# Attention: GpSimd adds the probabilities of two key tiles at once, and the query weights are split earlier

### Which function is being tuned?

```python
q = (x @ Wq).reshape(b, n, HEADS, DIM_HEAD).transpose(0, 2, 1, 3)
k = (context @ Wk).reshape(b, m, HEADS, DIM_HEAD).transpose(0, 2, 1, 3)
v = (context @ Wv).reshape(b, m, HEADS, DIM_HEAD).transpose(0, 2, 1, 3)
scores = jnp.einsum('bhnd,bhmd->bhnm', q, k) * scale
attn = jax.nn.softmax(scores, axis=-1)
out = jnp.einsum('bhnm,bhmd->bhnd', attn, v)
return out.transpose(0, 2, 1, 3).reshape(b, n, HIDDEN) @ Wo + bo
```

### What was edited?

In steps 0 to 14 GpSimd adds two neighbouring key tiles with one instruction of 128x2048, into two halves: tiles 2 and 3 to tiles 0 and 1, then 4 and 5, and so on to 10 and 11. Tile 12 is added to the first half, and a last add joins the halves in `accG`. That is 5 adds of 2048 columns and 2 of 1024 where there were 12 of 1024. The ring holds four pairs of tiles and one place for tile 12, there is one `accG` for two, and the last step adds single tiles as before. The split of the query weights into a high and a low part in step 0 moves: ScalarE's half goes ahead of the first step, VectorE's behind the 10th maximum piece instead of the 18th. Some buffers change their place in memory.

```diff
+ALONE = tuple(t for t in range(1, KT) if t not in LAST_V)
+G_PAIRS = KT // 2
+G_ADDS = G_PAIRS + 1
+RING_PAIRS = 4
+LAST_ADD = (STEPS - 1) * G_ADDS + len(ALONE)
...
-        probs = sb("probs", [P, RING, 2 * QC])
-        accG = [sb(f"accG{i}", [P, 2 * QC]) for i in range(2)]
+        probs = sb("probs", [P, 2 * RING_PAIRS + 1, 2 * QC])
+        halves = sb("halves", [P, 2, 2 * QC])
+        accG = sb("accG", [P, 2 * QC])
...
         def place(S, t):
-            return (S * KT + t) % RING
+            if t == KT - 1:
+                return 2 * RING_PAIRS
+            return 2 * ((S * G_PAIRS + t // 2) % RING_PAIRS) + t % 2
...
-            for S in range(STEPS):
+            for S in range(STEPS - 1):
...
-                for n, t in enumerate(t for t in range(1, KT) if t not in shared):
-                    if p == 1 and n == 0 and c > 0:
+                for pair in range(1, G_PAIRS):
+                    if p == 1 and pair == 1 and c > 0:
                         inverse(c - 1)
...
-                    pool.tensor_tensor(total[0:r], so_far[0:r], probs[0:r, place(S, t)], ALU.add).then_inc(g_add, 1)
+                    pool.wait_ge(a_probs, S * KT + 2 * pair + 2)
+                    at_least(pool, g_add, S * G_ADDS + pair - 1)
+                    here = place(S, 2 * pair)
+                    so_far = probs[:, place(S, 0):place(S, 0) + 2] if pair == 1 else halves[:]
+                    pool.tensor_tensor(halves[:], so_far, probs[:, here:here + 2], ALU.add).then_inc(g_add, 1)
+                r = rows_of(KT - 1)
+                pool.wait_ge(a_probs, (S + 1) * KT)
+                pool.wait_ge(g_add, S * G_ADDS + G_PAIRS - 1)
+                pool.tensor_tensor(halves[0:r, 0], halves[0:r, 0], probs[0:r, place(S, KT - 1)], ALU.add).then_inc(g_add, 1)
+                pool.wait_ge(g_add, S * G_ADDS + G_PAIRS)
+                at_least(pool, p_sum, S)
+                pool.tensor_tensor(accG[:], halves[:, 0], halves[:, 1], ALU.add).then_inc(g_add, 1)
...
             def split_high(S):
                 if S == 0:
-                    act.wait_ge(mem["d_ident"], 32)
-                    act.activation(wq_hi[:], wq[:], ACT.Copy).then_inc(a_split, 1)
                     act.wait_ge(mem["a_t"], QT)
...
+            act.wait_ge(mem["d_ident"], 32)
+            act.activation(wq_hi[:], wq[:], ACT.Copy).then_inc(a_split, 1)
             for S in range(STEPS):
...
+            def split_weights():
+                dve.wait_ge(a_split, 1)
+                dve.tensor_tensor(wq_lo[:], wq[:], wq_hi[:].bitcast(F32), ALU.subtract).then_inc(v_split, 1)
+
             def split_low(S):
-                if S == 0:
-                    dve.wait_ge(a_split, 1)
-                    dve.tensor_tensor(wq_lo[:], wq[:], wq_hi[:].bitcast(F32), ALU.subtract).then_inc(v_split, 1)
...
+                        if n == DIVIDE_AFTER[0] and S == 0:
+                            split_weights()
...
-                parts = [accG[S % 2]]
+                parts = [accG if S < STEPS - 1 else halves[:, 0]]
```

More of the change, by code:

```diff
@@ L484 @@
 LAST_V = (3, 5, 7, 9, 11, 12)
-G_ADDS = KT - 1
+ALONE = tuple(t for t in range(1, KT) if t not in LAST_V)
[3 more added lines that the diff above has]
+LAST_ADD = (STEPS - 1) * G_ADDS + len(ALONE)
 RUNS = (range(0, 5), range(5, 9), range(9, KT))
@@ L498 @@
 DIVIDE_AFTER = (10, 10, 16, 18)
-SEEN = {3: 4, 5: 6, 7: 8, 9: 10, 11: 12}
 NORM_AFTER = 8
@@ L502 @@
 SPLIT_AFTER, SPLIT_PIECE = 8, 18
-RING = 8
 def score_products(run):
@@ L561, in attention @@
         M = sb("M", [P, QC], F32R)
-        seed = sb("seed", [P, 2 * QC])
+        seed = mem["seed"]
         maxima_rows = nc.dram_tensor("scratch_maxima", (2, QT * (QC + P)), F32, kind="Internal").ap()
@@ L593, in place, with added @@
         def place(S, t):
-            return (S * KT + t) % RING
+            if t == KT - 1:
+                return 2 * RING_PAIRS
+            return 2 * ((S * G_PAIRS + t // 2) % RING_PAIRS) + t % 2
+        def added(t):
+            return max(t // 2, 1)
         def piece_of(n):
@@ L650, in inverse @@
                 pool.tensor_tensor(shift3[:], nmean3[:], rstd3[:], ALU.mult).then_inc(g_shift3, 1)
-            for S in range(STEPS):
+            for S in range(STEPS - 1):
                 c, p = divmod(S, PAIRS)
-                total = accG[S % 2]
-                shared = LAST_V if S == STEPS - 1 else ()
-                for n, t in enumerate(t for t in range(1, KT) if t not in shared):
-                    if p == 1 and n == 0 and c > 0:
+                for pair in range(1, G_PAIRS):
+                    if p == 1 and pair == 1 and c > 0:
@@ new lines, in gpsimd_part @@
+                pool.wait_ge(g_add, S * G_ADDS + G_PAIRS)
+                at_least(pool, p_sum, S)
+                pool.tensor_tensor(accG[:], halves[:, 0], halves[:, 1], ALU.add).then_inc(g_add, 1)
+            S, total = STEPS - 1, halves[:, 0]
+            for n, t in enumerate(ALONE):
+                pool.wait_ge(a_probs, S * KT + t + 1)
+                pool.wait_ge(g_add, S * G_ADDS + n)
+                so_far = probs[:, place(S, 0)] if n == 0 else total
+                pool.tensor_tensor(total, so_far, probs[:, place(S, t)], ALU.add).then_inc(g_add, 1)
@@ L678, in exp @@
                 act.wait_ge(p_qk, 2 * (g + 1))
[L679 to L687, removed]
+                before, old = (S - 1, t) if t == KT - 1 else divmod(S * 2 * G_PAIRS + t - 2 * RING_PAIRS, 2 * G_PAIRS)
+                if before >= 0:
+                    act.wait_ge(p_pv, before * KT + old + 1)
+                    if before < STEPS - 1:
+                        act.wait_ge(g_add, before * G_ADDS + (G_PAIRS if old == KT - 1 else added(old)))
+                    elif old in LAST_V:
+                        act.wait_ge(v_add, LAST_V.index(old) + 1)
                     else:
-                        act.wait_ge(g_add, before * G_ADDS + max(old, 1))
+                        act.wait_ge(g_add, before * G_ADDS + ALONE.index(max(old, 1)) + 1)
                 act.activation(probs[0:r, place(S, t)], st[g % 2][0:r, :], ACT.Exp, scale=DH ** -0.5).then_inc(a_probs, 1)
@@ L958, in sums @@
                     pe.wait_ge(v_add, len(LAST_V))
-                    pe.wait_ge(g_add, STEPS * G_ADDS - len(LAST_V))
+                    pe.wait_ge(g_add, LAST_ADD)
                     pe.wait_ge(v_o, S * DIVS)
@@ L1158, in attention_read @@
             engine.wait_ge(mem["v_add"], len(LAST_V))
-            engine.wait_ge(mem["g_add"], STEPS * G_ADDS - len(LAST_V))
+            engine.wait_ge(mem["g_add"], LAST_ADD)
         def sync_part(sp):
@@ L1934, in program @@
                                     ("V", [P, KT, HID], F32),
-                                    ("x1T", [P, DK, QC], F32),
                                     ("mxp", [P, 2, TILE_U, len(KC)], F32),
@@ L1945, in program @@
                 mem[name] = nc.alloc_sbuf_tensor_at(name, [P, DK, HID], F32R, offset=start + (n + 1) * part_room)
+            mem["x1T"] = nc.alloc_sbuf_tensor_at("x1T", [P, DK, QC], F32, offset=start + 5 * part_room)
+            mem["seed"] = nc.alloc_sbuf_tensor_at("seed", [P, 2 * QC], F32, offset=start + 6 * part_room)
             mem["v_mask"] = outer.enter_context(nc.semaphore("v_mask"))
```

### What does the profiler show before the change?

How to read it: one execution, slowest core, us unless ns; L and a number is a source line. 1 busy time by engine, 2 the same in 40 slices (tenths; PEclk the granted TensorE clock), 3 DMA queues, 4 the chain that set the end, 5 groups by cost and what they waited for, 6 DMA issues and landing times.

```text
span 853.9 us, 12715 instructions
## 1 busy us (share of the span) xinstructions
PE 829.8 (97%) x4698; PEld 503.1 (59%) x4698; DVE 572.0 (67%) x1154; ACT 427.7 (50%) x579; POOL 566.7 (66%) x366
## 2 busy tenths in 40 slices
PE   8997999999999999999999999999999999999994
PEld 4654645555556555555555555554578798885441
DVE  4798877678657688667687667675776844335553
ACT  3254476556545666544676554666374323423332
POOL 0354299999996999996999996999101063323444
PEclk9999999999999999999999999999999999999998
DMA  8212400100000300000200000105099011574320
GB/s 265 87 49 93 137 20 26 51 2 26 26 1 26 101 1 26 26 1 27 85 15 26 27 1 26 62 14 199 7 305 333 3 59 43 178 265 141 111 77 19
DMA packets 61309, 63.77 MB, mean 75 GB/s; under 512 B 4024, under 2 KB 51904, under 8 KB 61248
## 3 DMA queue, kind: packets, MB, share of 16 engines
q1 hardware_dynamic: 55008, 54.81, 20.3%
q0 software_dynamic: 2688, 6.31, 2.0%
q10 hardware_dynamic: 3552, 1.84, 0.7%
HBM read 44.83 MB, written 19.16 MB: 75 GB/s over the span
## 4 chain that ended last, share of the span: by engine, by line
PE 87%; DVE 9%; issue 1%; ACT 1%; POOL 1%; POOLq 0%; DVEq 0%
PE st L912 21%; PE av L949 21%; PE mx L897 6%; PE bg L1560 5%; PE bu L1560 4%; PE bt L1569 4%; PE bgu L1849 3%; PE misc L966 2%; PE misc L871 2%; PE bank_a L398 2%; PE bank_a L423 2%; PE bgu L1846 1%; PE br L1569 1%; PE mx L981 1%; PE misc L981 1%
## 5 line engine op out<-in xcount | busy, mean ns | idle before, releaser
L668 POOL TENSOR_TENSOR accG<-accG,probs 128x1024 f32<-128x1024 f32 (+1 forms) x170 | 409.1, 2407 | 26.9 <-ACT probs L690 9.7
L690 ACT ACTIVATE probs<-st 128x1024 f32<-128x1024 f32 (+1 forms) x208 | 212.7, 1025 | 128.9 <-PE st L912 124.1
L761 DVE TENSOR_REDUCE mxp<-mx 128x1 f32<-128x512 f32 x285 | 185.7, 683 | 9.6 <-PE mx L897 8.6
L949 PE MATMUL av<-probs,V 128*64 128x512 f32 (+1 forms) x832 | 189.1, 597 | 0.8 <-ACT probs L690 0.8
L897 PE MATMUL mx<-K_hi,Q_hi 64*128 64x512 f32 (+1 forms) x405 | 131.6, 368 | 1.0 <-DVE mxp L758 0.6
L949 PEld LDWEIGHTS av<-probs,V 128*64 128x64 f32 (+1 forms) x832 | 57.8, 136 | 111.3 <-issue 94.0
L912 PE MATMUL st<-Q_hi,K_hi 64*128 64x512 f32 (+1 forms) x416 | 118.0, 453 | 1.3 <-ACT probs L690 1.3
L912 PE MATMUL st<-Q_lo,K_hi 64*128 64x512 f32 (+1 forms) x416 | 112.1, 399 | 0.0
L912 PE MATMUL st<-Q_hi,K_lo 64*128 64x512 f32 (+1 forms) x416 | 108.6, 392 | 0.0
L897 PEld LDWEIGHTS mx<-K_hi,Q_hi 64*128 64x128 f32 x405 | 66.4, 185 | 29.3 <-issue 12.2
L912 PE MATMUL st<-M,ones_r 64*128 64x512 f32 (+1 forms) x288 | 81.0, 395 | 0.0
(11 more groups left out here) (276 smaller groups left out, 1442.7 us busy)
## 6 DMA issues: line engine op xcount, KB each, us to landing
seed<-scratch_maxima SPq DMA_DIRECT2D x16, 512.0 KB, 3.8
w_gate_up<-in_gate_up SPq DMA_DIRECT2D x4, 2048.0 KB, 11.6
w_down<-in_down SPq DMA_DIRECT2D x2, 2048.0 KB, 9.3
scratch_sorted_x<-zero SPq DMA_DIRECT2D x6, 514.0 KB, 7.0
xs<-scratch_sorted_x SPq DMA_DIRECT2D x24, 128.5 KB, 2.4
scratch_base<-zero SPq DMA_DIRECT2D x6, 512.0 KB, 9.9
base<-scratch_base SPq DMA_DIRECT2D x24, 128.0 KB, 2.0
xring<-in_x SPq DMA_DIRECT2D x4, 512.0 KB, 8.8
```

Of the source, the lines that this page charges most:

```text
L668: pool.tensor_tensor(total[0:r], so_far[0:r], probs[0:r, place(S, t)], ALU.add).then_inc(g_add, 1)
L690: act.activation(probs[0:r, place(S, t)], st[g % 2][0:r, :], ACT.Exp, scale=DH ** -0.5).then_inc(a_probs, 1)
L761: dve.tensor_reduce(mxp[:, F % 2, h * QT + i, j:j + 1], bank[:, 0:kn], AX.X, ALU.max).then_inc(v_mx, 1)
L949: mm = pe.matmul(av[h * DH:(h + 1) * DH, :], V[0:r, t, (2 * p + h) * DH:(2 * p + h + 1) * DH], probs[0:r, place(S, t), h * QC:(h + 1) * QC ...
```

### What were the times without the change?

| | before |
|---|---|
| median of 3 runs | 855.91 us (855.76 to 855.93) |
| profiled execution, its own time / span | 855.67 us / 853.9 us |
| PE busy | 829.8 us (97%) |
| VectorE (DVE) busy | 572.0 us (67%) |
| GpSimd (POOL) busy | 566.7 us (66%) |
| ScalarE (ACT) busy | 427.7 us (50%) |
| share of the chain that ended last | PE 87%, DVE 9% |
| granted TensorE clock | 0.993 |

### What was expected?

The prediction took TensorE as the limit in the attention, with GpSimd mattering only through the sums. Its terms, 1.9 + 1.0 - 0.6 = 2.3 us more, gave 858.2 us, range 855.6 to 861.6 us.

### Did it help?

Run time went up by 0.64%.

| | before | changed |
|---|---|---|
| median | 855.85 us (6 runs, 855.75 to 857.26) | 861.04 us (6 runs, 860.01 to 863.77) |
| ratio, with its 95% interval | | 1.0064 (1.0053 to 1.0075) |
| profiled execution, its own time / span | 855.67 / 853.9 us | 863.07 / 861.3 us |

The change makes the kernel 0.64% slower, by 5.2 us in the medians; the profiled execution lies 2.0 us above the median of its runs. The page after shows GpSimd (POOL) with less work (566.7 us before) and VectorE (DVE) with 11 us more, though it has no new instruction.

A forecast was written before the change was run, and what follows sets the result against it.

The forecast's parts named there:

- The earlier split: In step 0, splitting the query weights earlier takes away about the 0.6 us that TensorE waits for VectorE.
- The wait in the last step: In the last step TensorE comes to the sums at 586.85 us; they are ready at 588.7, a wait of 1.9 us.
- The slack in the ordinary steps: GpSimd's sums lose their 2.6 us of slack before TensorE comes; 0.1 us of wait in some ten steps, 1.0 us.
- The size of a pair add: On GpSimd an add of 2048 columns takes an estimated 4.54 us, a pair 4.7 us with its gap.
- The sum of 2.3 us: For the whole kernel: 1.9 + 1.0 - 0.6 = 2.3 us more, 858.2 us.
- The prediction's own way to a time of about 862 us: If a pair add costs two whole adds, each step waits some 0.5 us: about 862 us; no separate chance given.

### Why the change made the kernel slower, and where the prediction fell short

The main cause is GpSimd's pair adds, which cost in two ways. They lock out VectorE's subtractions, and with them TensorE, for longer (about 3.5 us), and they end later in the last step, where TensorE waits 1.9 us and then loses 1.7 us more to a granted clock of 0.51. The earlier split gives 0.6 us back. That makes 6.5 us, and the attention took 513.5 us in the profiles against 507.0; the kernel took 861.04 us against 855.85.

1. **VectorE is locked out for longer (2.55 us in steps 2, 6 and 10, and 1.0 in step 0; not foreseen).** Four steps of sixteen split the queries into two parts with a VectorE subtraction that reads two inputs from SBUF. While GpSimd runs an add that began earlier, this subtraction doesn't advance: alone it takes 1.22 us, in the kernel before, under single adds of 2.4 us, it took 1.5 to 3.4 us, and in the changed one, under pair adds of 4.6 us, 4.5 to 4.7 us. The next maxima come late, and TensorE is held up by 0.85 us in each of steps 2, 6 and 10. With the third pair add of those steps cut to a small rest, the subtraction took 1.22 us, the steps 30.5 us as before the change, and the kernel 858.2 us. VectorE's subtractions with one input in PSUM kept their time (0.68 us) beside the pair adds. The trace shows the lock from both sides: in step 6 of the changed kernel the subtraction ended 1.1 us behind the pair add that was running when it came; in the kernel before it got in between two adds, and the second of them took 3.17 us and not 2.4. The Trainium skill, "SBUF — State Buffer", section "Who interferes with whom", states that a VectorE instruction with two SBUF inputs contends with a GpSimd instruction that reads SBUF, that the port pair they share is an exclusive lock, and that the order of issue decides who blocks. The trace agrees, with these numbers.

2. **The wait in the last step (1.9 us, foreseen) and the slow clock behind it (1.7 us, not foreseen).** The prediction held that the last adds can't start before key tile 9, that they then take 14.3 us, and that TensorE, which has no maxima pieces to do in the last step, would wait 1.9 us for them. It did: its weight loads idled 2.25 us ahead of the sums where 0.36 is usual. What the prediction lacked is what comes after the wait. TensorE had worked only 0.72 us of 2.5, and its granted clock was then 0.51, that is 1.2 GHz of 2.4, for 3.5 us, so that sums and values took 5.28 us and not 3.58. With GpSimd's join of the two halves left out there and the sums taken by TensorE from both halves, the wait went and the clock stayed at 1.00. The last step fell from 30.60 to 27.89 us, the price of four more matmuls, 0.9 us, included, and the kernel took 859.2 us. The two other kernels that kept the wait (the third pair add cut, and pair adds without the earlier split) kept the long last step too, 30.57 and 30.61 us. The Trainium skill, "TensorE: Matmul & The Clock Gate", section "Part 1: The HAM clock gate", gives the same two levels and puts the low one down to idleness; the trace agrees with both.

3. **The slack in the ordinary steps (1.0 us forecast, none measured).** The prediction found GpSimd's sums ready just as TensorE comes for them and allowed 0.1 us of wait in some ten steps. The arithmetic was right: in step 6 the join ended at 301.19 and TensorE's load followed at 301.25, with the usual idle time. But the steps that don't split queries kept their length within 0.06 us. The term was too large.

4. **The size of a pair add (right).** From adds of 256 and 1024 columns (0.778 and 2.409 us) the prediction worked out 4.54 us for 2048. By its own rate of 2.12 ns a column the sum is 4.58, a slip of 0.04 us that decides nothing, and 4.58 was measured, 0.24 us less than two single adds. GpSimd's busy time fell by 17 us, and none of that was on the path.

5. **The earlier split (0.6 us of gain forecast, 0.6 measured, but step 0 became 0.3 us longer).** Alone, on the kernel before, it took 0.8 us off step 0 and 0.9 off the kernel, 854.9 us. With pair adds but without the earlier split, step 0 was 31.18 us long and the kernel took 861.7 us; with it these were 30.54 and 861.04, the second difference within the spread of the runs. So the term was sound. What made step 0 longer than its 30.22 us before is the lock of point 1: pair adds without the earlier split cost it 1.0 us, and in the changed kernel TensorE waits 1.01 us behind the moved subtraction, which took 4.1 us under the first pair add.

The forecast was slower, 858.2 us; the direction was right and 861.04 lies in the range of 855.6 to 861.6. That it does is in part luck. The sum of 2.3 us has two terms that held (1.9 and -0.6) and one that was too large (1.0), and it lacks the lock on VectorE (3.5) and the slow clock (1.7), more than twice the sum. The prediction's own way to a time of about 862 us was a pair add that costs as much as two single ones and a wait in each step; neither happened.

With the third pair add of the splitting steps cut and the last join left to TensorE at once, the attention took 508.2 us, 5.3 less than in the changed kernel, and the kernel 856.8 us. The 1.2 us that remain against the kernel before are the four more matmuls (0.9) and step 0 (0.3).

**What stays open.** The attention lost 6.5 us in the profiles and the kernel 5.2 us in the medians. The stages before the attention differ from one execution to the next: in eight profiled kernels it began between 99.75 and 102.14 us, with no order that follows the edits in the attention, and the new places of two tensors in memory alone gave 856.00 against 855.99 us. That this spread makes up the 1.3 us is likely and not shown.

### What carries over to other kernels?

The length of one GpSimd instruction is a cost by itself: here a VectorE subtraction with two SBUF inputs was shut out for as long as the GpSimd add that was running went on, and TensorE, the bottleneck, waited behind it. Before merging GpSimd instructions, list VectorE's instructions with two SBUF inputs in the same stretch and see who waits behind them. Grouping work also moves its end to the last input of a group, so look at the wait at the consumer in every kind of step, the short last one above all, and price a wait of TensorE like the one here, of 1.9 us, with the slow matmuls that followed it, 1.7 us more.

### What did the hardware show that was not expected?

- The lock between VectorE and GpSimd costs both. A subtraction that came under an add ended 1.1 us behind it, where alone it takes 1.22; an add that came while the subtraction ran took 3.17 us in place of 2.4, and a pair add 5.62 in place of 4.58.
- A stop of 1.81 us of TensorE's matmuls, in a stretch of 2.5 us in which it worked 0.72 us, was followed by a granted clock of 0.51 for about 3.5 us: the wait cost 1.7 us on top of its 1.9.
- GpSimd's add of 65 partitions takes as long as that of 128 (2.38 and 2.41 us for 1024 columns).
- Four matmuls more in one accumulation group of sums took 0.9 us, twice the 0.45 estimated for them; the eight took 1.94 us where four take 1.08.
